# Mixture-of-experts stage: the order of the 127 segments, and the way their rows are added to the output

### Which function is being tuned?

```python
def _L1_ffn_ref(hidden_states, w_gate, w13, w2):
    E, K, H, I = (64, 8, 256, 96)
    x = hidden_states.reshape(-1, orig_shape[-1])
    probs = softmax(x @ w_gate)
    topk_w, topk_idx = top_k(probs, K)
    topk_w = topk_w / sum(topk_w, axis=-1, keepdims=True)
    combine = zeros((T, E)).at[arange(T)[:, None], topk_idx].add(topk_w)
    h = einsum('th,ehd->etd', x, w13)
    gate, up = (h[..., :I], h[..., I:])
    y = einsum('eti,eih->eth', silu(gate) * up, w2)
    return einsum('eth,te->th', y, combine)
...
x = x + _L1_ffn_ref(_layernorm(x, axis=-1), L1_ffn_w_gate, L1_ffn_w13, L1_ffn_w2)
```

### Which lines change?

The segments run in two phases. Segment i below 64 (TK) is the beginning of tile i, with the expert that holds the tile's first row; segments 64 to 126 are the beginnings of experts 1 to 63, each with the tile that holds the expert's first row (a segment whose expert begins at a tile's first row is not needed by any token). In the first phase TensorE reads `gT_all` directly, without the copy to `gs_buf`; in the second w13 and w2 are at fixed addresses. In the first phase ScalarE takes all results of the second product, in the second VectorE does. All 64 picks are plain indirect DMAs without an addition; they go to `w13`, whose experts are no longer needed by then, each after a wait on `m_h`, and VectorE adds them to `xt` when its part of the loop is over. The routing arithmetic that numbers the segments is other and shorter ahead of the gathers, and longer behind them.

```diff
+    ADDED = 0
+    WB = KH * I2
+        picks = w13[:, 0:(K - ADDED) * NT * DM].rearrange("p (k t d) -> p k t d", k=K - ADDED, t=NT)
...
 # sync engine
             def load_w2(i):
-                sp.load(expert_of[i % 2], te_row[0:1, i:i + 1])
-                e = sp.snap(expert_of[i % 2], min_val=0, max_val=E - 1)
-                sp.dma_start(w2_buf[i % W2_RING][0:I, :], a["L1_ffn_w2"].rearrange("e p d -> (e p) d")[bass.ds(e * I, I), :]).then_inc(...)
+                if i < TK:
...
+                else:
+                    w2_rows = a["L1_ffn_w2"][i - TK + 1]
+                sp.dma_start(w2_buf[i % W2_RING][0:I, :], w2_rows).then_inc(w2_in[i % W2_RING], 16)
...
             for t in range(NT):
-                sp.wait_ge(picked[t], 16 * K)
+                sp.wait_ge(s["out_tile"], t + 1)
                 sp.dma_start(out.rearrange("b (h p) d -> p (b h) d", p=P)[:, t, :], xt[:, t, :]).then_inc(s["stored_out"], 16)
...
 # GpSimd, in the loops over k and t
                     if k >= 1:
                         pool.wait_ge(picked[t], 16 * k)
-                    pool.indirect_dma_start(xt[:, t, :], None, y_dram, bass.IndirectOffsetOnAxis(ap=slot[:, n:n + 1], axis=0), compute_op=ALU.add
-                                            ).then_inc(picked[t], 16)
+                    where = bass.IndirectOffsetOnAxis(ap=slot[:, n:n + 1], axis=0)
+                    if k < ADDED:
+                        pool.indirect_dma_start(xt[:, t, :], None, y_dram, where, compute_op=ALU.add).then_inc(picked[t], 16)
+                    else:
+                        r = (k - ADDED) * NT + t
+                        pool.wait_ge(s["m_h"], TK + ((r + 1) * DM - 1) // WB)
+                        pool.indirect_dma_start(picks[:, k - ADDED, t, :], None, y_dram, where).then_inc(picked[t], 16)
...
 # VectorE, routing: 17 instructions ahead of the copy of idx become 5
-            st.add(v.tensor_scalar(tile_first, base, 1.0 / P, -FLOOR, ALU.mult, ALU.add))
...
+            st.link(v.scalar_tensor_tensor(out=tile_last, in0=tend, scalar=tile_at, in1=ones[:, 0:E], op0=ALU.is_le, op1=ALU.mult, accum_out=t8[4][:, 0:1]))
+            v.tensor_scalar(t8[6][:, 0:1], t8[4][:, 0:1], float(E - 1), float(WB), ALU.min, ALU.mult).then_inc(s["segs"], 1)
...
-            st.link(v.tensor_scalar(seg_off, seg_off, float(P), None, ALU.mult))
-            st.link(v.tensor_tensor(probs, mask, seg_off.unsqueeze(1).broadcast_to([P, NT, E]), ALU.mult))
+            st.link(v.tensor_scalar(tile_base, tile_first, float(P), None, ALU.mult))
+            st.link(v.tensor_tensor(tile_last, tile_base, base, ALU.is_lt))
+            st.link(v.scalar_tensor_tensor(out=limit, in0=tile_base, scalar=float(P), in1=tile_last, op0=ALU.add, op1=ALU.mult))
+            st.link(v.tensor_tensor(shift, numbers, tile_base, ALU.subtract))
+            st.link(v.tensor_tensor(probs, key, each(limit), ALU.is_le))
+            st.link(v.tensor_tensor(probs, probs, each(shift), ALU.mult))
+            st.link(v.tensor_tensor(probs, probs, mask, ALU.mult))
             st.link(v.tensor_tensor(key, key, probs, ALU.add))
...
 # VectorE, the loop and behind it
             def take_y(i):
-                if i % 2 == 0:
+                if i >= TK:
                     q = i // 2
                     v.wait_ge(s["m_y_ps"], i + 1)
...
             turns([(4, TK, weigh_ends), (1, SEGS, gate_up), (4, TK, weigh), (0, SEGS, turn_act), (-1, SEGS, take_y)])
+
+            for k in range(K - ADDED):
+                together = 4 if k < K - ADDED - 1 else 1
+                for t0 in range(0, NT, together):
+                    tiles_ = slice(t0, t0 + together)
+                    for t in range(t0, t0 + together):
+                        v.wait_ge(picked[t], 16 * (ADDED + k + 1))
+                    ins = v.tensor_tensor(xt[:, tiles_, :], xt[:, tiles_, :], picks[:, k, tiles_, :], ALU.add)
+                    if k < K - ADDED - 1:
+                        st.link(ins)
+                    else:
+                        ins.then_inc(s["out_tile"], 1)
...
 # ScalarE
             def copy_g(i):
-                act.load(tile_regs[i % 2], tau_row[0:1, i:i + 1])
...
+                if i >= TK:
+                    act.load(tile_regs[i % 2], tau_row[0:1, i - TK + 1:i - TK + 2])
...
-            turns([(3, TK, take_gT), (2, SEGS, copy_g), (1, SEGS, silu), (-1, SEGS, take_y)])
+            turns([(3, TK, take_gT), (2, SEGS, copy_g), (1, SEGS, silu), (-1, TK, take_y)])
...
 # TensorE
             def up(i):
-                e = pe.snap(expert_regs[i % 2], min_val=0, max_val=E - 1)
-                pe.wait_ge(s["m_gs"], i + 1)
+                if i < TK:
+                    at_ = pe.snap(expert_regs[i % 2], min_val=0, max_val=(E - 1) * WB)
+                    pe.wait_ge(s["m_gT"], i + 1)
+                else:
+                    at_ = (i - TK + 1) * WB
+                    pe.wait_ge(s["m_gs"], i - TK + 1)
...
                 for k in range(KH):
-                    ins = pe.matmul(ps[:, 2 + i % 2, 0:I2], gs_buf[i % 3][:, k * P:(k + 1) * P],
-                                    w13[:, bass.ds(e * (KH * I2) + k * I2, I2)], start=k == 0, stop=k == KH - 1)
+                    tokens = gT_all[:, i, k * P:(k + 1) * P] if i < TK else gs_buf[i % 3][:, k * P:(k + 1) * P]
+                    weights = w13[:, k * I2:(E - 1) * WB + (k + 1) * I2]
+                    weights = weights[:, bass.ds(at_, I2)] if i < TK else weights[:, at_:at_ + I2]
+                    ins = pe.matmul(ps[:, 2 + i % 2, 0:I2], tokens, weights, start=k == 0, stop=k == KH - 1)
```

More of the change, by code:

```diff
@@ L154, in mamba_ffn_attention_moe @@
                  "logits logit_shift logit_exp mask rank counts segs seg_ps seg_rows slots onehots row_onehots onehots_read idx_ps idx xln_stored wdense wdense_stored "
-                 "lev lev_ps lev_row landed y_filled "
-                 "m_T m_gT m_w m_gs m_h m_silu m_act m_aT m_actT m_y_ps m_y_even m_y_odd").split()
+                 "lev lev_ps lev_row landed y_filled out_tile "
+                 "m_T m_gT m_w m_gs m_h m_silu m_act m_aT m_actT m_y_ps m_y_a m_y_b").split()
         s = {n: sem(n) for n in names}
@@ L203, in mamba_ffn_attention_moe @@
         te_row = wgate[0:1, :, :].rearrange("p k e -> p (k e)").bitcast(I32)
-        tau_row = small[0:1, 620:748].bitcast(I32)
+        tau_row = small[0:1, 620:684].bitcast(I32)
         lev_row = small[0:1, 748:812].bitcast(I32)
         icol = ctxT[:, 960:1024]
[L207 to L210, removed]
+        tile_first, tile_last, limit, shift, tile_base = (rest[:, i, :] for i in range(2, 7))
+        numbers = small[:, 176:240]
+        neg_ids, tile_at = t8[11], t8[12][:, 0:1]
         rows = y_dram.rearrange("r d -> (r d)")[0:T * ROW].rearrange("(r d) -> r d", d=ROW)
@@ L229, in mamba_ffn_attention_moe @@
         w_terms = small[:, 448:512]
+        picks = w13[:, 0:(K - ADDED) * NT * DM].rearrange("p (k t d) -> p k t d", k=K - ADDED, t=NT)
         def y_sem(i):
-            return (s["m_y_even"], i // 2 + 1) if i % 2 == 0 else (s["m_y_odd"], i // 2 + 1)
+            return (s["m_y_a"], i + 1) if i < TK else (s["m_y_b"], i - TK + 1)
         def turns(parts):
@@ L293, in load_w2 @@
             def load_w2(i):
-                sp.load(expert_of[i % 2], te_row[0:1, i:i + 1])
-                e = sp.snap(expert_of[i % 2], min_val=0, max_val=E - 1)
-                sp.dma_start(w2_buf[i % W2_RING][0:I, :], a["L1_ffn_w2"].rearrange("e p d -> (e p) d")[bass.ds(e * I, I), :]).then_inc(w2_in[i % W2_RING], 16)
+                if i < TK:
+                    sp.load(expert_of[i % 2], te_row[0:1, i:i + 1])
+                    at_ = sp.snap(expert_of[i % 2], min_val=0, max_val=(E - 1) * WB)
+                    w2_rows = a["L1_ffn_w2"].rearrange("e p d -> (e p d)")[bass.ds(at_ * (I * H // WB), I * H)].rearrange("(p d) -> p d", p=I)
+                else:
+                    w2_rows = a["L1_ffn_w2"][i - TK + 1]
+                sp.dma_start(w2_buf[i % W2_RING][0:I, :], w2_rows).then_inc(w2_in[i % W2_RING], 16)
             def pair_landed(q):
@@ L371, in _ @@
             st.add(pool.iota(t8[0], [[P, NT]], base=0, channel_multiplier=1, allow_small_or_imprecise_dtypes=True))
+            st.add(pool.iota(tile_at, [[0, 1]], base=0, channel_multiplier=P, allow_small_or_imprecise_dtypes=True))
+            st.add(pool.iota(numbers, [[P, E]], base=TK * P - P, channel_multiplier=0, allow_small_or_imprecise_dtypes=True))
             st.add(pool.iota(neg_ids, [[-P, NT]], base=0, channel_multiplier=-1, allow_small_or_imprecise_dtypes=True))
@@ L384, in _ @@
             pool.wait_ge(s["x3"], NT)
-            st.link(pool.iota(pos_at, [[P, TK]], base=0, channel_multiplier=1, allow_small_or_imprecise_dtypes=True))
+            st.add(pool.iota(pos_at, [[P, TK]], base=0, channel_multiplier=1, allow_small_or_imprecise_dtypes=True))
+            st.wait()
             pool.wait_ge(s["idx"], 1)
@@ L767, in _ @@
-            v.sem_inc(s["segs"], 1)
```

(51 more changed lines are left out.)

### What did one profiled run look like?

How to read it: one execution, slowest core, us unless ns; L and a number is a source line. 1 busy time by engine, 2 the same in 40 slices (tenths; PEclk the granted TensorE clock), 3 DMA queues, 4 the chain that set the end, 5 groups by cost and what they waited for, 6 DMA issues and landing times.

```text
span 544.4 us, 8708 instructions
## 1 busy us (share of the span) xinstructions
PE 365.7 (67%) x1732; PEld 242.7 (45%) x1735; DVE 371.3 (68%) x968; ACT 281.2 (52%) x668; POOL 273.3 (50%) x203
## 2 busy tenths in 40 slices
PE   6565576776666355768613899999999999990000
PEld 3222232322222123346612688888877777770000
DVE  3887799999999879998589677777744444440000
ACT  3859556665553169642256576766755555550000
POOL 5320685655665025310002776666250476888885
PEclk9868699998999757569555799999999999996555
DMA  8998995000000010000840689888776889996555
GB/s 241 315 326 318 384 388 206 1 1 1 0 1 0 1 39 0 2 1 0 258 130 24 193 276 285 247 271 273 215 190 187 208 191 229 226 222 123 69 80 123
DMA packets 69027, 85.02 MB, mean 156 GB/s; under 512 B 7578, under 2 KB 50290, under 8 KB 68978
## 3 DMA queue, kind: packets, MB, share of 16 engines
q1 hardware_dynamic: 56370, 65.57, 36.7%
q0 software_dynamic: 12608, 18.91, 17.9%
HBM read 48.67 MB, written 35.78 MB: 155 GB/s over the span
## 4 chain that ended last, share of the span: by engine, by line
PE 40%; DVE 29%; issue 11%; POOL 5%; ACT 4%; DMA 4%; POOLq 3%; SPq 2%; DVEq 0%; ACTq 0%
PE ps L1295 13%; PE ps L1314 9%; DVE big L523 7%; DVE big L535 5%; POOL xt L406 5%; PE ps L1124 3%; PE ps L1305 3%; PE ps L1283 3%; POOLq L401 2%; PE ps L1106 2%; DMA g<-in_L_ffn_w_dram 2%; DMA wgate<-in_L_ffn_w_gate_dram 2%; DVE big L446 2%; PE ps L1231 1%; PE ps L1081 1%
## 5 line engine op out<-in xcount | busy, mean ns | idle before, releaser
L406 POOL DMA_INDIRECT xt<-y_dram,g x64 | 98.6, 1541 | 56.7 <-SPq L300 40.1
L1295 PE MATMUL ps<-w,area 128*128 x508 | 107.8, 335 | 1.0 <-ACT area L1015 0.4
L368 POOL TENSOR_TENSOR big<-w,big 128x1024 f32<-128x1024 f32 x32 | 75.2, 2352 | 63.4 <-ACT w L905 40.3
L394 POOL DMA_INDIRECT area<-y_dram,g x64 | 60.7, 949 | 67.5 <-DVE g L770 40.3
L810 DVE SCALAR_TENSOR_TENSOR area<-ps,area 128x96 f32<-128x96 f32 x127 | 40.3, 318 | 76.3 <-ACT area L1021 73.2
L1295 PEld LDWEIGHTS ps<-w,area 128*128 128x128 f32 x508 | 81.9, 191 | 14.0 <-issue 12.3
L523 DVE TENSOR_TENSOR_SCAN big<-ps,big 128x1024 f32<-128x1024 f32 x32 | 72.9, 2279 | 2.8 <-ACT ps L897 2.8
L1124 PE MATMUL ps<-big,ident 128*128 128x512 f32 x128 | 63.2, 617 | 1.3 <-DVE big L535 1.3
L1314 PE MATMUL ps<-g,area 96*128 96x256 f32 x202 | 63.5, 396 | 0.4 <-DMA g<-in_L_ffn_w_dram 0.3
L1015 ACT COPY area<-big 128x257 f32 x127 | 52.0, 409 | 15.7 <-issue 10.6
L1021 ACT ACTIVATE area<-ps 128x96 f32<-128x96 f32 x127 | 31.5, 248 | 27.5 <-PE ps L1295 27.1
(11 more groups left out here) (259 smaller groups left out, 624.5 us busy)
## 6 DMA issues: line engine op xcount, KB each, us to landing
y_dram<-w SPq DMA_DIRECT2D x2, 8192.0 KB, 34.7
y_dram<-area SPq DMA_DIRECT2D x64, 256.0 KB, 3.5
w<-in_L_ffn_w_dram SPq DMA_DIRECT2D x16, 768.0 KB, 9.6
g<-in_L_ffn_w_dram SPq DMA_DIRECT2D x101, 96.0 KB
ctxT<-in_L_ffn_w_dram SPq DMA_DIRECT2D x26, 96.0 KB
area<-in_L_ffn_w_dram SPq DMA_DIRECT2D x2, 1024.0 KB, 10.5
xt<-in_x_dram SPq DMA_DIRECT2D x1, 1024.0 KB, 5.8
y_dram<-area SPq DMA_DIRECT2D x1, 1024.0 KB, 5.5
```

The lines of the kernel that those rows point to most:

```text
L368: pool.tensor_tensor(pair(lb[2 + m % 2]), bsb[m % 2].unsqueeze(1).broadcast_to([P, NH, 512]), du[:, :, 512 * c:512 * c + 512], ALU.mult).t ...
L394: pool.indirect_dma_start(g_buf[j % GATHERS], None, rows, bass.IndirectOffsetOnAxis(ap=idx[:, j:j + 1], axis=0)).then_inc(gathered[j % GAT ...
L406: pool.indirect_dma_start(xt[:, t, :], None, y_dram, bass.IndirectOffsetOnAxis(ap=slot[:, n:n + 1], axis=0), compute_op=ALU.add).then_inc( ...
L1295: ins = pe.matmul(ps[:, 2 + i % 2, 0:I2], gs_buf[i % 3][:, k * P:(k + 1) * P], w13[:, bass.ds(e * (KH * I2) + k * I2, I2)], start=k == 0, ...
```

### How long did it take before?

| what | before |
|---|---|
| time, median of 3 runs | 549.58 us (548.19 to 551.7) |
| time of the profiled execution | 546.21 us |
| its span, first to last instruction | 544.4 us |
| mean granted TensorE clock | 0.834 |
| busy: TensorE, VectorE, ScalarE, GpSimd | 67%, 68%, 52%, 50% |
| share of the chain that ended last: TensorE, VectorE, issue, GpSimd | 40%, 29%, 11%, 5% |
| first gather of the tiles after 299 us, last gather, first pick, last pick (start) | 299.63, 382.65, 390.66, 537.42 us |

### Faster or slower?

The edit saved 2.7% of the run time.

The kernel with the change takes 534.45 us (median of 4 runs, 532.61 to 535.95), against 548.88 us before: ratio 0.973, 95% interval 0.9699 to 0.9761. The profiled execution took 534.9 us, its span 533.2 us against 544.4.

A forecast was written before the change was run, and what follows sets the result against it. TensorE's loop and GpSimd's picks were taken to set the end: 465 us plus 48 picks of 1.25 is 525, less about 4 for the loop, plus 6 of tail: span near 527 against 544.4. Predicted 531 us, range 519 to 543.

The forecast's parts named there:

- The price of a plain pick: GpSimd's picks: 0.95 us like a gather against 1.54, 1.25 with the pause; all 64 take 80 us instead of 118.
- The first pick, forecast near 440 us: GpSimd's first pick: early tokens lie mostly in expert beginnings, the second phase, so near 0.73 of the loop, about 440 us.
- the spread of before: First pick before: 390.66 us, about 0.47 of the loop; the same spread within the second half was taken to give 0.73.
- the picks for k = 2 would set the end: GpSimd's queue: k = 2 starts at 0.87 of the loop, 465 us; 48 picks of 1.25 us then end latest, at 525.
- The loop's gain, "perhaps 4 us": TensorE's loop: fixed addresses save some issue time and gathers start some 2 us earlier, together perhaps 4 us.
- The tail, 6 us forecast: End of the span: only VectorE's last addition lies there, about 6 us from last pick to end.
- The way to a slower kernel: k = 2 near 480 us, 48 picks ending at 540, loop slowed by VectorE taking second-phase results: 556 us; slower 0.04.

### Why was the prediction nearly right, and which steps failed?

The main cause of the outcome is the price of a pick on GpSimd. A pick that added during the transfer kept GpSimd busy for 1.54 us and came every 1.85; a plain one takes 0.97 and comes every 1.25 to 1.31. With plain picks alone, in the old order, the kernel took 530.36 us (0.967 of before, interval 0.960 to 0.974); with the whole change it takes 534.45 (0.973, interval 0.970 to 0.976). The order alone, with picks that add, cost 19 us (566.8, one run, against 547.53). So the two-phase order adds nothing measurable to what the picks bring.

- **The price of a plain pick, taken from the gathers (0.95 us, 1.25 with the pause), held**: 0.967 on average. The 64 picks took 83.6 us instead of the 80 reckoned: until 481 us some waited up to 0.71 us, and six late ones took 1.13 to 1.24 us. The profile puts some of those waits down to TensorE, but the part of `w13` that they needed had long been free: the pick at 462.10 is the 15th and needs 73 segments, which were through by 412.5. What ended them is open.
- **The first pick, forecast near 440 us because early tokens lie in expert beginnings, went at 443.40.** The reason, early tokens, is shown: with the tiles taken in reverse, tiles 7 to 4 went from 406.11 to 409.87 us, tile 3 at 435.29, tile 0 at 442.73, and the kernel took 525.11 us. The place in the loop was forecast too early, though, and the pace too slow. By 443.40 TensorE had made the first product of 99 of the 127 segments, 35 of the second phase, 0.78 of the loop instead of 0.73. A part of this is that a pair counts as landed three pairs later, six segments or some 7 us at 1.21 us each, in either order; the forecast halved the spread of before and this delay with it, an estimated 3 us too little. The two errors nearly cancelled, and that is luck.
- **That the picks for k = 2 would set the end was wrong.** After the first pick none waited over 0.71 us. The end is the first pick plus the 83.6 us of all 64, then 6.2 us to the end of the span. The forecast had 525 us for the end of the picks and took off 4 for the loop, 521; it was 527.0.
- **The loop's gain, "perhaps 4 us", was mis-sized: one of its reasons was off, the other was half the story.** The gathers did not start 2 us earlier (295.75 against 295.67), since VectorE only waited for TensorE instead, and the routing that got longer behind them ended 1.9 us later. All the same the loop ended 10.5 us earlier, as a segment from 400 to 440 us took 1.21 us instead of 1.42. The fixed address was only half of that: with TensorE's register for the address of `w13` put back the pace stayed at 1.23, with ScalarE taking every second result at 1.26, and with both at 1.40. With both, the profiled execution had its first pick at 449.70 and a span 4.9 us longer than the change's. Three of its four runs took 539.8 to 541.12 us, the fourth 532.72, no longer than the change; so that the faster loop gives some 5 us, through the first pick, is likely and not shown.
- **The tail, 6 us forecast, took 6.2.** The last pick starts at 526.04 and VectorE's last addition 3.6 us later. The Trainium skill, page "DMA: Bandwidth & Descriptors", section "Anatomy of one DMA", fits such a DMA with about 2.0 us plus its bytes over 436 GB/s, an estimate of 2.3 us for these 131 KB; the trace has 2.6 from the end of the issue to the addition and 3.6 from its start, so it agrees roughly if counted from the end.
- **The way to a slower kernel, by late picks for k = 2 and by VectorE taking all results of the second phase, did not come about.** No pick after the first waited long. And VectorE's part did not slow the loop: with the register put back in both cases, a segment took 1.23 us with VectorE taking all results and 1.40 with ScalarE taking every second one.

In spans the gain was 11.2 us where 17 to 18 were forecast. The forecast's own first pick, 440 less the 4 us of the loop, and 80 us of picks make 516; the pick came 7.4 us later and the 64 took 3.6 us longer, which gives the measured 527.0. The forecast missed by only 6 us because it had 5 us for a wait at k = 2 that did not occur.

### What carries over to other kernels?

In a queue that issues in a fixed order, ask when the first entry becomes ready: here 57 us of waiting ahead of an unbroken run of 64 picks used up what the faster loop of the new order could give, and taking the same entries in reverse, at 525.11 us, gave 7 to 9 us back (the ratio 0.960 against 0.973, the medians 9.3 us apart). Price a DMA that adds against a plain one plus an addition on an engine that is idle by then. An engine that is shown busy for the whole of a window can still be slowed: count its instructions in the window.

### What did the runs show of the hardware that was not expected?

A pick that adds makes many more packets. The page's queue of GpSimd's DMAs, before and after, has the same bytes and 6144 packets less, 96 for each pick; the run with the new order and picks that add has the 12608 of before:

```profile
q0 software_dynamic: 12608, 18.91, 17.9%
```

```profile
q0 software_dynamic: 6464, 18.91, 12.8%
```

VectorE's additions sometimes lengthen a pick. In the change VectorE's first eight additions ran back to back, and the picks beside them kept to 0.95 us; later ones came singly, and the pick that began towards the end of such an addition took longer:

```profile
480.95 10.03 DVE L847 TENSOR_TENSOR xt<-xt,w 128x1024 f32<-128x1024 f32 x8
...
484.62 0.95 POOL L421 DMA_INDIRECT w<-y_dram,g  x1 [0.30 <-SPq L306]
...
497.67 1.23 DVE L847 TENSOR_TENSOR xt<-xt,w 128x1024 f32<-128x1024 f32 x1 [3.97 <-DMA w<-y_dram,g]
498.57 1.14 POOL L421 DMA_INDIRECT w<-y_dram,g  x1 [0.30 <-issue]
```

With plain picks in the old order, a pick beside the first of eleven additions was held longer still, and the next ones not at all:

```profile
492.98 13.81 DVE L841 TENSOR_TENSOR xt<-xt,w 128x1024 f32<-128x1024 f32 x11
...
493.07 1.94 POOL L411 DMA_INDIRECT w<-y_dram,g  x1 [0.30 <-SPq L302]
495.32 0.95 POOL L411 DMA_INDIRECT w<-y_dram,g  x1 [0.31 <-issue]
```

In the change and the five runs with plain picks, 32 picks began within the first microsecond of an addition of four tiles that stood alone or first in its series. All 32 took longer, and all ended some 0.8 us after that addition (taken as 1.25 us long where the trace shows several as one), however early in it they had begun, as if the addition had held them. The first eight of the change show nothing of this because no pick began in the first microsecond of the series.

The Trainium skill, page "SBUF — State Buffer", section "SBUF: two separate sides", states that a VectorE operation with two SBUF inputs and a GpSimd operation that reads SBUF lock each other out of a shared port, the one that starts first for its whole instruction. The 32 longer picks fit that. The picks beside the later additions of a series, undisturbed, do not, so overlap alone is not the reason; why they were not held was not tried.
